# Expert blocks in another order: VectorE empties the output banks, ScalarE scales, GpSimd adds the gathered row

## The chip, the core and the metric

One NeuronCore of a Trainium2 chip runs the whole program in one launch. The metric is the time on the device in microseconds (us). The engines are TensorE (PE), VectorE (DVE), ScalarE (ACT), GpSimd (POOL) and SyncE (SP, which here only issues transfers). They run side by side, each through its own list of instructions in the order written, and wait for each other by semaphores.

## What is computed

A perceiver layer over x of 128 x 32 rows of 512: cross attention, self attention, and a mixture of four experts, each an attention of 16 heads over the rows routed to it. The change lies in the last part alone:

```python
for e in range(e_total):
    member = (top2 == e).any(-1)
    w_tok = jnp.where(member, probs[..., e], 0.0)
    order = jnp.argsort((~member).astype(jnp.int32), axis=-1, stable=True)
    xg = jnp.take_along_axis(x, order[..., None], axis=1)
    ...
    q = (xg @ wq[e] + bq[e]).reshape(b, s, h, hd)   # k, v alike
    att = jnp.einsum('bqhd,bkhd->bhqk', q, k) * sm_scale
    att = jax.nn.softmax(jnp.where(validg[:, None, None, :], att, -1e9), axis=-1)
    y = jnp.einsum('bhqk,bkhd->bqhd', att, v).reshape(b, s, d)
    y = y @ wo[e] + bo[e]
    out = out.at[bidx, order].add(wg[..., None] * y)
```

Each row of x is a member of two experts. So each output row is x + the sum of two terms w (y Wo + bo).

## The kernel before

The program has two norm phases, the cross and the self attention, and `moe_phase`, the expert phase, which is the last. The rows routed to an expert stand together in memory and are worked off in 35 blocks of 256 rows (BLOCKS), each of two tiles of 128 rows (j = 0 and 1). The code is unrolled by Python: for each engine one loop `for s in range(BLOCKS)` writes out its instructions, and the order in that text is the order on the engine. Nothing else sets it.

TensorE is the same before and after the change. In block s it computes the products (keys `k`, queries `q`, values `v`) of block s + 1, in chunks of one PSUM bank each, the output product `o` of tile 1 of block s - 1 and of tile 0 of block s, and between the chunks the attention of block s: for each tile `scores` (into four banks `e_bank_s`), four `turn`s (transposes of the exponentials through the bank `e_bank_t`), `sums` (probabilities times values, into `e_bank_o`) and `turn_sums`. A product in full precision is three passes, hi x hi, hi x lo and lo x hi. The order of the chunks in a block is k0, k1, q0, v0, o0, q1, v1, o1, and they take the two banks `e_bank_k` in turn: k1 writes the bank that o1 of the block before was written to, v1 that of o0. So a chunk waits until the one two before it has been emptied (`s_k_free`). `project_at(s, j)` names the chunk with the output product of tile j of block s: o1 of block s for tile 0, o0 of block s + 1 for tile 1.

VectorE: `shift` takes the maximum of a bank of scores and writes scores minus maximum to `e_ex`, `total_of` sums the exponentials, `turned` with r = 3 copies one of the four transposed banks, `normalise` and `output` empty `e_bank_o`, `codes` and `settings` prepare masks, weights of the rows (`wt`) and row numbers (`put`), and `add_bias(s, j)` adds wt x bo to the gathered output rows x[j].

ScalarE: `exp`, the copies `turned` of the other three transposed banks, `keys`, `queries`, `values` (which empty the product banks), `w_hi` and `rows_hi` (the hi parts of weights and rows), `output_hi` (the hi part of the attention output) and `result(s, j)`, which empties the output bank, scaled by wt, to y[j].

GpSimd: `w_lo`, the remainders of the weights (`e_w`, L2165), `output_lo`, the remainder of the attention output (L2191), `rows_in`, the gather of the output rows so far (L2174), `rows_out`, the add y + x (L2183) and the scatter of the rows (L2185). The gather waits for both scatters of the block before, since two experts may own the same row.

SyncE's queue loads weights (`load_w`, which waits for GpSimd's remainder of the weight before), rows, codes and biases (`load_bo`), stores the values (`store_v`) and loads them again as rows for `sums` (`load_v`, L2084).

Of the kernel before, what the change touches and what calls it, by code (L numbers as in the profile page):

```python
# [20 lines left out]
ALU = mybir.AluOpType  # L21
ACT = mybir.ActivationFunctionType
X = mybir.AxisListType.X

P = 128
BATCH = 128
LQ = 32
D = 512
# [3 lines left out]
HG = P // DH  # L32
# [334 lines left out]
def due(eng, s, value):  # L367

    if not isinstance(value, int) or value > 0:
        eng.wait_ge(s, value)  # L370
# [1481 lines left out]
def moe_phase(nc, scale, w_d, bias_d, bo_d, comp_d, tab_d, exp_d, v_d, out_d):  # L1852
# [54 lines left out]
    def project_at(s, j):  # L1907

        return chunk_at[(s, ("o", 1)) if j == 0 else (s + 1, ("o", 0))]
# [7 lines left out]
    with ExitStack() as ctx:  # L1917
# [18 lines left out]
        ot = sb("e_ot", [P, C, P])  # L1936
        oth = [sb(f"e_oth{k}", [P, C, P], F32R) for k in range(2)]
        x = [sb(f"e_x{b}", [P, D]) for b in range(2)]
        y = [sb(f"e_y{b}", [P, D]) for b in range(2)]
        ident = sb("e_ident", [P, P])  # L1940
        mk = sb("e_mk", [P, TB + 1, HG, META])
# [54 lines left out]
        s_v_out = [sem(f"e_s_v_out{b}") for b in range(2)]  # L1996
        s_vw_in = [sem(f"e_s_vw_in{b}") for b in range(2)]
        s_x_in = [sem(f"e_s_x_in{b}") for b in range(2)]
        s_xb = sem("e_s_xb")
        s_y = sem("e_s_y")  # L2000
        s_y_out = [sem(f"e_s_y_out{b}") for b in range(2)]

# [7 lines left out]
        def wait_free(eng, at):  # L2010

            bank, u = at
            eng.wait_ge(s_k_free[bank], u + 1)

        @block.sync
        def _(sp):
# [11 lines left out]
                sp.dma_start(raw[m][:], w_d[e, m]).then_inc(s_w_in[m], 16)  # L2028

            def load_bo(e, s):  # L2030
                due(sp, s_xb, TB * (s - 1))
                sp.dma_start(bo[s % 2][:], bo_d[e].broadcast_to([P, D])).then_inc(s_bo_in[s % 2], 16)

            def load_rows(at, n):
# [112 lines left out]
        def _(pool):  # L2147
# [13 lines left out]
            def w_lo(n, m, k):  # L2161

                pool.wait_ge(s_w_hi, 2 * split_at[n, m] + k + 1)
                part = part_of(m, k)
                nc.gpsimd.tensor_tensor(w[m][1][part], raw[m][part], w[m][0][part].bitcast(F32),  # L2165
                                        ALU.subtract).then_inc(s_w_split, 1)
# [11 lines left out]
            def rows_out(s, j):  # L2178

                m = s * TB + j  # L2180
                wait_free(pool, project_at(s, j))
                pool.wait_ge(s_xb, m + 1)
                nc.gpsimd.tensor_tensor(y[j][:], y[j][:], x[j][:], ALU.add).then_inc(s_y, 1)  # L2183
                pool.wait_ge(s_y, m + 1)
                nc.gpsimd.indirect_dma_start(out_d, bass.IndirectOffsetOnAxis(ap=put[s % 2][:, j:j + 1], axis=0),  # L2185
                                             y[j][:], None, bounds_check=TOK - 1, oob_is_err=False)\
                    .then_inc(s_y_out[j], 16)
# [8 lines left out]
            for s in range(BLOCKS):  # L2196
                more = s + 2 <= LAST
                if s > 0:
                    output_lo(s * TB - 1)
                    rows_out(s - 1, 0)  # L2200
                if more:
                    for k in range(2):
                        w_lo(s + 2, KQ, k)
                output_lo(s * TB)
                for k in range(2):
                    w_lo(s, OQ, k)
                if s > 0:
                    rows_out(s - 1, 1)
                else:
                    pool.wait_ge(s_zero_out, 32)  # L2210
                if more:
                    for k in range(2):
                        w_lo(s + 2, QQ, k)
                rows_in(s, 0)
                rows_in(s, 1)
                if more:
                    for k in range(2):
                        w_lo(s + 2, VQ, k)
# [199 lines left out]
        def _(act):  # L2418
# [19 lines left out]

            def result(s, j):

                bank, u = project_at(s, j)
                act.wait_ge(s_k[bank], u + 1)
                act.wait_ge(s_wt, 2 * s + 2)
                due(act, s_y_out[j], 16 * s)
                nc.scalar.activation(y[j][:], bank_k[bank][:], ACT.Copy, scale=wt[s % 2][:, j:j + 1])\  # L2445
                    .then_inc(s_k_free[bank], 1)

            def keys(n, i):

# [78 lines left out]
                rows_hi(1, i)  # L2528
            for k in range(2):
                w_hi(1, QQ, k)  # L2530
            for r in range(HG):
                exp(0, r)
            for k in range(2):
                w_hi(1, VQ, k)
# [1 line left out]
            for s in range(BLOCKS):  # L2536
                n = s + 1
                going = s < LAST
                more = s + 2 <= LAST
                if s > 0:  # L2540
                    result(s - 1, 0)
                turned(s, 0, 0)
                if s > 0:
                    output_hi(s - 1, 1)
                turned(s, 0, 1)
                if going:
                    keys(n, 0)
                turned(s, 0, 2)
                if going:
                    keys(n, 1)  # L2550
                if more:
                    w_hi(s + 2, KQ, 0)
                    w_hi(s + 2, KQ, 1)
                exp(s * TB + 1, 0)
                exp(s * TB + 1, 1)
                if going:
                    queries(n, 0)
                exp(s * TB + 1, 2)
                exp(s * TB + 1, 3)
                if going:  # L2560
                    values(n, 0)
                output_hi(s, 0)

                if s > 0:
                    result(s - 1, 1)
                turned(s, 1, 0)
                w_hi(s, OQ, 0)
                turned(s, 1, 1)
                if going:
                    queries(n, 1)  # L2570
                w_hi(s, OQ, 1)
                turned(s, 1, 2)
                if more:
                    w_hi(s + 2, QQ, 0)
                if going:
                    values(n, 1)
                if more:
                    rows_hi(s + 2, 0)
                if going:
                    exp(n * TB, 0)  # L2580
                    exp(n * TB, 1)
                if more:
                    rows_hi(s + 2, 1)
                if going:
                    exp(n * TB, 2)
                    exp(n * TB, 3)
                if more:
                    w_hi(s + 2, QQ, 1)
                    w_hi(s + 2, VQ, 0)
                    w_hi(s + 2, VQ, 1)  # L2590
            output_hi(LAST, 1)
            result(LAST, 0)
# [3 lines left out]
        def _(dve):  # L2596
# [86 lines left out]

            def add_bias(s, j):

                dve.wait_ge(s_x_in[j], 16 * s + 16)
                dve.wait_ge(s_wt, 2 * s + 2)
                dve.wait_ge(s_bo_in[s % 2], 16 * (s // 2) + 16)
                nc.vector.scalar_tensor_tensor(out=x[j][:], in0=bo[s % 2][:], scalar=wt[s % 2][:, j:j + 1],  # L2689
                                               in1=x[j][:], op0=ALU.mult, op1=ALU.add).then_inc(s_xb, 1)  # L2690

            dve.wait_ge(s_const, 4)
            small(nc.vector.tensor_reduce(isone[:], isone4[:], X, ALU.add), s_own, 1)
# [20 lines left out]
            for s in range(BLOCKS):  # L2714
# [1 line left out]
                going = s < LAST  # L2716
                more = s + 2 <= LAST
                if s > 0:
                    for j in range(TB):
                        add_bias(s - 1, j)  # L2720
                turned(s, 0, HG - 1)
                for r in range(HG):
                    shift(s * TB + 1, r)
                    if r == 1:
                        normalise(s, 0)
                output(s, 0)
                for r in range(HG):
                    total_of(s * TB + 1, r)
                if going:
                    edges(n)  # L2730
                    codes(n)
                settings(s)

                turned(s, 1, HG - 1)
                if going:
# [81 lines left out]
```

## Time and profile before

| | |
|---|---|
| median of 3 runs | 3590.56 us (3590.11 to 3600.09) |
| profiled execution | 3598.14 us, span of its trace 3596.4 us |
| mean granted clock of TensorE | 0.939 |
| TensorE busy | 3166.4 us, 88% of the span |
| VectorE busy | 1898.1 us, 53% |
| ScalarE busy | 1607.5 us, 45% |
| GpSimd busy | 1610.6 us, 45% |

Busy is the time in which the engine worked on an instruction; waiting for a semaphore and issuing a transfer don't count for it. A matmul's end is modelled, so neighbouring matmul groups overlap by 0.1 to 0.2 us in the timeline. "Idle before, <-releaser" is the engine's idle time ahead of an instruction and what ended it; "issue" means that the profile shows nothing that it waited for.

### The profile page before, as it was taken

The numbers are of one execution on the slowest core, as the hardware profiler recorded it, in microseconds if no ns is written. First come the engines' busy times: TensorE is split into PE (matmuls) and PEld (weight loads), VectorE is DVE, ScalarE is ACT, GpSimd is POOL, SyncE is SP. The second block draws the span as 40 slices with busy tenths as digits, with TensorE's granted clock in tenths as the row PEclk, the third lists the DMA queues.
The fourth block names the chain that finished last, engine by engine and source line by source line (L and its number), as shares of the span: only waits on it lengthen the run. The fifth ranks groups of instructions, "written<-read, shape, count | busy, mean of one in ns | idle before, by whom it ended". The sixth has DMA issues, their size and how long they took to land. (4 is left out here: it accounts for less than half of the span.)

```text
span 3596.4 us, 102907 instructions
## 1 busy us (share of the span) xinstructions
PE 3166.4 (88%) x40987; PEld 2581.9 (72%) x40987; DVE 1898.1 (53%) x3868; ACT 1607.5 (45%) x3285; POOL 1610.6 (45%) x1238
## 2 busy tenths in 40 slices
PE   8619999999999995999998488888888888888887
PEld 6517777777777774778777477777777777777776
DVE  5105454545454543566666365555555655555555
ACT  3214444444444442322221355555555555555553
POOL 1002222222222222455555365666666666666664
PEclk9759999999999997999999699999999999999998
DMA  4592121212121212122212554555555555555551
GB/s 152 202 346 63 54 63 54 63 54 63 54 63 54 62 55 75 47 81 69 106 59 76 183 185 163 175 171 177 167 187 182 176 179 185 180 178 174 178 174 62
DMA packets 279580, 448.64 MB, mean 125 GB/s; under 512 B 94979, under 2 KB 160644, under 8 KB 260614
## 3 DMA queue, kind: packets, MB, share of 16 engines
q1 hardware_dynamic: 240070, 341.59, 29.7%
q10 hardware_dynamic: 22912, 51.72, 3.8%
q0 software_dynamic: 16320, 51.40, 3.7%
q8 instruction: 202, 3.31, 0.4%
q14 instruction: 76, 0.62, 0.1%
HBM read 328.52 MB, written 119.22 MB: 124 GB/s over the span
## 5 line engine op out<-in xcount | busy, mean ns | idle before, releaser
L2165 POOL TENSOR_TENSOR e_w<-e_raw,e_w 128x1024 fp32r<-128x1024 f32 x274 | 648.9, 2381 | 294.2 <-ACT e_w L2437 291.7
L2247 PE MATMUL e_bank_k<-e_xt,e_w 128*128 128x256 f32 x3360 | 508.7, 306 | 4.6 <-issue 2.6
L2247 PEld LDWEIGHTS e_bank_k<-e_xt,e_w 128*128 128x128 f32 x3360 | 463.1, 208 | 14.2 <-issue 8.9
L630 PE MATMUL c_bank_k<-c_cth,c_wk 128*128 128x512 f32 x1536 | 415.4, 412 | 0.8 <-DVE c_vend L923 0.8
L630 PE MATMUL c_bank_k<-c_wv,c_cth 128*128 128x512 f32 x1536 | 414.0, 411 | 0.0
L791 ACT ACTIVATE c_probs<-c_bank_s,c_negmax 128x257 f32<-128x257 f32 x512 | 236.8, 473 | 332.5 <-DVE c_negmax L877 240.6
L2494 ACT ACTIVATE e_ex<-e_ex 128x512 f32<-128x512 f32 x280 | 176.6, 632 | 361.3 <-DVE e_ex L2653 361.3
L871 DVE COPY c_v<-c_bank_k 128x512 f32<-128x512 f32 x256 | 177.1, 692 | 292.2 <-PE c_bank_k L630 290.2
L630 PEld LDWEIGHTS c_bank_k<-c_cth,c_wk 128*128 128x128 f32 x1536 | 271.5, 190 | 82.4 <-issue 26.4
L630 PEld LDWEIGHTS c_bank_k<-c_wv,c_cth 128*128 128x128 f32 x1536 | 269.9, 189 | 80.2 <-issue 26.0
L2328 PE MATMUL e_bank_t<-e_ident,e_ex 128*128 128x128 f32 x1120 | 189.7, 297 | 148.8 <-ACT e_pt L2500 144.1
L580 POOL TENSOR_TENSOR c_tail<-c_vl,c_probs 128x128 f32<-128x128 f32 x128 | 52.1, 407 | 552.2 <-ACT c_probs L791 552.2
L2437 ACT ACTIVATE e_w<-e_raw 128x1024 fp32r<-128x1024 f32 x274 | 278.6, 1055 | 2.1 <-DMA e_raw<-w 2.1
L2328 PEld LDWEIGHTS e_bank_t<-e_ident,e_ex 128*128 128x128 f32 x1120 | 138.9, 151 | 181.1 <-issue 173.9
L563 POOL TENSOR_TENSOR c_cth<-c_ct,c_cth 128x1024 fp32r<-128x1024 f32 x64 | 153.0, 2391 | 239.5 <-ACT c_cth L773 239.5
L2689 DVE SCALAR_TENSOR_TENSOR e_x<-e_bo,e_wt,e_x 128x512 f32<-128x512 f32 x70 | 111.8, 1630 | 264.1 <-DMA e_x<-out,e_put 264.0
L2265 PE MATMUL e_bank_k<-e_w,e_xt 128*128 128x512 f32 x840 | 239.0, 422 | 1.8 <-issue 1.7
L778 ACT ACTIVATE c_kt<-c_bank_k,c_bias 128x512 f32<-128x512 f32 x256 | 176.3, 689 | 137.1 <-PE c_bank_k L630 136.2
L662 PE MATMUL c_bank_t<-c_ident,c_probs 128*128 128x128 f32 x1024 | 154.5, 274 | 91.8 <-ACT c_probs L791 90.4
L2651 DVE TENSOR_REDUCE e_negmax<-e_bank_s 128x4 f32<-128x512 f32 x280 | 190.9, 682 | 70.9 <-PE e_bank_s L2317 70.5
L2265 PE MATMUL e_bank_k<-e_w,e_oth 128*128 128x512 f32 x840 | 225.3, 411 | 2.2 <-POOL e_oth L2191 2.2
L662 PEld LDWEIGHTS c_bank_t<-c_ident,c_probs 128*128 128x128 f32 x1024 | 127.6, 141 | 127.3 <-ACT c_probs L791 91.1
(251 smaller groups left out, 5944.3 us busy)
## 6 DMA issues: line engine op xcount, KB each, us to landing
e_raw<-w SPq DMA_DIRECT2D x140, 1024.0 KB, 5.3
rows_scratch<-c_pad ACTq DMA_DIRECT2D x4, 9520.0 KB, 32.1
e_vw<-values_scratch SPq DMA_DIRECT2D x140, 256.0 KB, 3.4
c_ct<-ctx_t SPq DMA_DIRECT2D x128, 256.0 KB
e_xr<-rows_scratch SPq DMA_DIRECT2D x35, 512.0 KB, 7.2
values_scratch<-e_vs SPq DMA_DIRECT2D x70, 256.0 KB, 5.8
e_bo<-bias_o SPq DMA_DIRECT2D x35, 256.0 KB, 7.2
n_x<-x SPq DMA_DIRECT2D x8, 1024.0 KB, 5.5
```

Source lines behind the costliest of these rows:

```text
L630: last = nc.tensor.matmul(bank_k[k][:], lhs, rhs, start=(c == 0 and q == 0), stop=(c == CC - 1 and q == 2))
L662: last = nc.tensor.transpose(bank_t[:, r * P:(r + 1) * P], probs[j % 2][:, r, u * P:(u + 1) * P], ident[:])
L778: nc.scalar.activation(kt[b][:, g, :, 0:LM], bank_k[k][:].rearrange("p (s k) -> p s k", s=PAIR), ACT.Identity, bias=bias[:, 1, g:g + 1]).t ...
L791: nc.scalar.activation(probs[b][:, r, :], bank_s[r][:, 0:LK], ACT.Exp, bias=negmax[b][:, r:r + 1], accum_out=total[b][:, r:r + 1]).then_in ...
L871: nc.vector.tensor_copy(v[b][:, s, u, :], bank_k[k][:]).then_inc(s_k_free[k], 1)
L2165: nc.gpsimd.tensor_tensor(w[m][1][part], raw[m][part], w[m][0][part].bitcast(F32), ALU.subtract).then_inc(s_w_split, 1)
L2247: last = nc.tensor.matmul(bank_k[bank][:, part * NB:(part + 1) * NB], w[m][a][:, c, g * P:(g + 1) * P], xt[d][:, c, :], start=(c == 0 and ...
L2265: last = nc.tensor.matmul(bank_k[bank][:], lhs[a][:, c, cols], w[m][d][:, c, :], start=(c == 0 and q == 0), stop=(c == C - 1 and q == 2))
L2328: last = nc.tensor.transpose(bank_t[:, g * P:(g + 1) * P], ex[:, r, g, :], ident[:])
L2437: nc.scalar.activation(w[m][0][part], raw[m][part], ACT.Copy).then_inc(s_w_hi, 1)
L2494: nc.scalar.activation(ex[:, r], ex[:, r], ACT.Exp, scale=scale).then_inc(s_exp, 1)
L2651: nc.vector.tensor_reduce(negmax[:, r, :], bank, X, ALU.max, negate=True).then_inc(s_max, 1)
```

## The change

Who does what with an output bank: before, ScalarE wrote y = wt x bank, VectorE wrote x = x + wt x bo beside it, and GpSimd added y + x. After, VectorE writes z = bank + bo to a new buffer and then frees the bank, ScalarE writes y = wt x z, and GpSimd adds y + x with x as gathered. VectorE no longer waits for the gather; GpSimd does, in `rows_out`.

And the order is changed on three engines. On ScalarE, `exp(.., 3)` of the next block's first tile and `result` move behind the first `turned`, the second halves of `w_hi` go between the exponentials, and `result` and `output_hi` of the second half move behind the first and second `turned`. On VectorE the second `add_bias` moves from the block's start to behind `settings`, and `output` ahead of the last `shift`. On GpSimd `rows_out(s - 1, 0)` moves down to stand with `rows_out(s - 1, 1)`, and `output_lo` goes between the two OQ weight remainders.

```diff
             def load_bo(e, s):
-                due(sp, s_xb, TB * (s - 1))
+                due(sp, s_z, TB * (s - 1))
...
             def rows_out(s, j):
                 m = s * TB + j
-                wait_free(pool, project_at(s, j))
-                pool.wait_ge(s_xb, m + 1)
+                pool.wait_ge(s_x_in[j], 16 * s + 16)
+                pool.wait_ge(s_scaled, m + 1)
                 nc.gpsimd.tensor_tensor(y[j][:], y[j][:], x[j][:], ALU.add).then_inc(s_y, 1)
...
             def result(s, j):
-                bank, u = project_at(s, j)
-                act.wait_ge(s_k[bank], u + 1)
+                act.wait_ge(s_z, s * TB + j + 1)
                 act.wait_ge(s_wt, 2 * s + 2)
                 due(act, s_y_out[j], 16 * s)
-                nc.scalar.activation(y[j][:], bank_k[bank][:], ACT.Copy, scale=wt[s % 2][:, j:j + 1])\
-                    .then_inc(s_k_free[bank], 1)
+                nc.scalar.activation(y[j][:], z[j][:], ACT.Copy, scale=wt[s % 2][:, j:j + 1]).then_inc(s_scaled, 1)
...
             def add_bias(s, j):
-                dve.wait_ge(s_x_in[j], 16 * s + 16)
-                dve.wait_ge(s_wt, 2 * s + 2)
+                bank, u = project_at(s, j)
+                dve.wait_ge(s_k[bank], u + 1)
                 dve.wait_ge(s_bo_in[s % 2], 16 * (s // 2) + 16)
-                nc.vector.scalar_tensor_tensor(out=x[j][:], in0=bo[s % 2][:], scalar=wt[s % 2][:, j:j + 1],
-                                               in1=x[j][:], op0=ALU.mult, op1=ALU.add).then_inc(s_xb, 1)
+                due(dve, s_scaled, TB * (s - 1) + j + 1)
+                nc.vector.tensor_tensor(z[j][:], bank_k[bank][:], bo[s % 2][:], ALU.add).then_inc(s_z, 1)
+                dve.wait_ge(s_z, s * TB + j + 1)
+                dve.sem_inc(s_k_free[bank], 1)
...
                 if s > 0:
-                    for j in range(TB):
-                        add_bias(s - 1, j)
+                    add_bias(s - 1, 0)
                 turned(s, 0, HG - 1)
                 for r in range(HG):
                     shift(s * TB + 1, r)
                     if r == 1:
                         normalise(s, 0)
-                output(s, 0)
+                    if r == 2:
+                        output(s, 0)
...
                 settings(s)
+                if s > 0:
+                    add_bias(s - 1, 1)
```

ScalarE from the last rows of one block to the first keys of the next, before. `e_ex` is an exponential, `e_w_0` a hi part of a weight, `e_pt` the copy of a transposed bank, `e_y` the result.

```order
L2489 ACTIVATE e_xt<-e_bank_t 128x512
L2494 ACTIVATE e_ex<-e_ex 128x512 x2
L2489 ACTIVATE e_xt<-e_bank_t 128x512
L2494 ACTIVATE e_ex<-e_ex 128x512 x2
L2437 ACTIVATE e_w_0<-e_raw 128x4x256
L2437 ACTIVATE e_w_0<-e_raw 128x1024 x2
L2445 ACTIVATE e_y<-e_bank_k,e_wt 128x512
L2500 ACTIVATE e_pt<-e_bank_t 128x512
L2509 ACTIVATE e_oth<-e_ot 128x512
L2500 ACTIVATE e_pt<-e_bank_t 128x512
L2462 ACTIVATE e_kt<-e_bank_k,e_bias_qk 128x256
```

And the same stretch now.

```order
L2489 ACTIVATE e_xt<-e_bank_t 128x512
L2494 ACTIVATE e_ex<-e_ex 128x512
L2439 ACTIVATE e_w_0<-e_raw 128x4x256
L2494 ACTIVATE e_ex<-e_ex 128x512
L2489 ACTIVATE e_xt<-e_bank_t 128x512
L2439 ACTIVATE e_w_0<-e_raw 128x1024
L2494 ACTIVATE e_ex<-e_ex 128x512
L2439 ACTIVATE e_w_0<-e_raw 128x1024
L2500 ACTIVATE e_pt<-e_bank_t 128x512
L2494 ACTIVATE e_ex<-e_ex 128x512
L2446 ACTIVATE e_y<-e_z,e_wt 128x512
L2500 ACTIVATE e_pt<-e_bank_t 128x512
```

Before, four exponentials, three weight copies and the result stood ahead of the first bank copy; now three exponentials and three weight copies do, each weight copy behind an exponential, and the fourth exponential and the result stand between the first bank copy and the second.

VectorE from the code masks of a block to the transposed bank of its second tile, and then the start of the next block, now. `e_z` is the new add.

```order
L2639 CAST e_codes_q<-e_bank_o 128x256
L2618 TENSOR_TENSOR e_wt<-e_mt,e_tb 128x8
L2620 CAST e_put<-e_mt 128x2
L2622 TENSOR_REDUCE e_wt<-e_wt 128x2
L2692 TENSOR_TENSOR e_z<-e_bank_k,e_bo 128x512
L2668 COPY e_pt<-e_bank_t 128x512
```

```order
L2659 TENSOR_REDUCE e_total<-e_ex 128x4 x4
L2662 RECIPROCAL e_inv<-e_total 128x16
L2692 TENSOR_TENSOR e_z<-e_bank_k,e_bo 128x512
L2668 COPY e_pt<-e_bank_t 128x512
L2653 TENSOR_REDUCE e_negmax<-e_bank_s 128x4
```

At the block's start, behind the reciprocal, there stood two bias adds of `e_x`; now one add of `e_z` stands there and one in the middle of the block.

GpSimd's queue over one block, before.

```order
L2191 TENSOR_TENSOR e_oth<-e_ot,e_oth 128x512
L2183 TENSOR_TENSOR e_y<-e_y,e_x 128x512
L2185 DMA out<-e_y,e_put 4096x512
L2165 TENSOR_TENSOR e_w_1<-e_raw,e_w_0 128x4x256 x2
L2191 TENSOR_TENSOR e_oth<-e_ot,e_oth 128x512
L2165 TENSOR_TENSOR e_w_1<-e_raw,e_w_0 128x1024 x2
L2183 TENSOR_TENSOR e_y<-e_y,e_x 128x512
L2185 DMA out<-e_y,e_put 4096x512
L2165 TENSOR_TENSOR e_w_1<-e_raw,e_w_0 128x4x256 x2
L2174 DMA e_x<-out,e_put 128x512 x2
L2165 TENSOR_TENSOR e_w_1<-e_raw,e_w_0 128x1024 x2
```

And now.

```order
L2193 TENSOR_TENSOR e_oth<-e_ot,e_oth 128x512
L2167 TENSOR_TENSOR e_w_1<-e_raw,e_w_0 128x4x256 x2
L2167 TENSOR_TENSOR e_w_1<-e_raw,e_w_0 128x1024
L2193 TENSOR_TENSOR e_oth<-e_ot,e_oth 128x512
L2167 TENSOR_TENSOR e_w_1<-e_raw,e_w_0 128x1024
L2185 TENSOR_TENSOR e_y<-e_y,e_x 128x512
L2187 DMA out<-e_y,e_put 4096x512
L2185 TENSOR_TENSOR e_y<-e_y,e_x 128x512
L2187 DMA out<-e_y,e_put 4096x512
L2167 TENSOR_TENSOR e_w_1<-e_raw,e_w_0 128x4x256 x2
L2176 DMA e_x<-out,e_put 128x512 x2
L2167 TENSOR_TENSOR e_w_1<-e_raw,e_w_0 128x1024 x2
```

The add and scatter of the first tile moved from the head of the queue to just ahead of those of the second, and both stand ahead of the QQ weight remainders (128x4x256 x2) and the gathers.

## Rows read from the trace of the kernel before

**Rows 1.** Windows: each engine's busy us (instructions), then PEclk, DMA share, GB/s.

```profile
2160.00:3560.00 1400.00, 1223.74 (x14783) 1069.01 (x14789) 813.21 (x1401) 758.22 (x1322) 890.01 (x504) 0.94 0.53 174
2862.00:2865.00 3.00, 3.00 (x16) 3.00 (x15) 0.00 (x0) 1.64 (x5) 2.97 (x3) 0.50 0.96 385
2206.50:2209.50 3.00, 3.00 (x10) 2.40 (x9) 1.49 (x3) 0.63 (x1) 0.47 (x1) 0.50 0.00 0
3308.50:3316.00 7.50, 5.24 (x62) 4.14 (x62) 4.62 (x8) 3.03 (x6) 4.66 (x2) 1.00 0.11 38
```

**Rows 2.** Waits of TensorE, 2160 to 3560 us: us in total, times, longest.

```profile
PE e_bank_t L2328 <- ACT e_pt L2500: 131.2, 66, 3.5
```

**Rows 3.** Timeline of TensorE: start us, us, line, [idle before it <-releaser].

```profile
2205.73 1.86 PE L2265 MATMUL e_bank_k<-e_w,e_xt 128*128 128x512 f32 x5 [1.71 <-issue]
...
2837.59 0.60 PE L2328 MATMUL e_bank_t<-e_ident,e_ex 128*128 128x128 f32 x4
...
2844.19 0.63 PE L2328 MATMUL e_bank_t<-e_ident,e_ex 128*128 128x128 f32 x4 [0.62 <-ACT e_pt L2500]
...
2848.06 2.06 PE L2340 MATMUL e_bank_o<-e_vw,e_pt 128*64 128x32 f32 x64
...
2853.79 1.60 PE L2247 MATMUL e_bank_k<-e_xt,e_w 128*128 128x256 f32 x12
...
2855.59 1.67 PE L2247 MATMUL e_bank_k<-e_xt,e_w 128*128 128x256 f32 x12
2860.70 0.63 PE L2328 MATMUL e_bank_t<-e_ident,e_ex 128*128 128x128 f32 x4 [3.45 <-ACT e_pt L2500]
...
2867.95 0.42 PE L2308 MATMUL e_bank_s<-e_codes_k,e_codes_q 26*64 26x512 bf16 x8
...
2877.09 0.41 PE L2288 MATMUL e_bank_o<-e_ident,e_mk 128*128 128x128 f32 x2 [0.60 <-DVE e_ot L2681]
...
3310.06 1.12 PE L2340 MATMUL e_bank_o<-e_vw,e_pt 128*64 128x32 f32 x32 [1.69 <-issue]
```

**Rows 4.** Timeline of ScalarE at the start of that block.

```profile
2856.57 2.93 ACT L2437 ACTIVATE e_w<-e_raw 128x1024 fp32r<-128x1024 f32 x3
...
2859.98 0.58 ACT L2500 ACTIVATE e_pt<-e_bank_t 128x512 f32<-128x512 f32 x1
```

**Rows 5.** Timeline of VectorE, the same block and its ends.

```profile
2838.28 0.16 DVE L2618 CAST e_put<-e_mt 128x2 uint32<-128x2 f32 x1
...
2847.54 0.69 DVE L2651 TENSOR_REDUCE e_negmax<-e_bank_s 128x4 f32<-128x512 f32 x1 [1.99 <-PE e_bank_s L2317]
...
2858.40 0.25 DVE L2660 RECIPROCAL e_inv<-e_total 128x16 f32<-128x16 f32 x1
2866.52 3.23 DVE L2689 SCALAR_TENSOR_TENSOR e_x<-e_bo,e_wt,e_x 128x512 f32<-128x512 f32 x2 [7.87 <-DMA e_x<-out,e_put]
...
2881.21 0.16 DVE L2618 CAST e_put<-e_mt 128x2 uint32<-128x2 f32 x1
...
2925.26 0.16 DVE L2618 CAST e_put<-e_mt 128x2 uint32<-128x2 f32 x1
```

**Rows 6.** Groups of VectorE, 2160 to 3560 us: xcount | busy us, mean ns | idle.

```profile
L2689 DVE SCALAR_TENSOR_TENSOR e_x<-e_bo,e_wt,e_x 128x512 f32<-128x512 f32 x64 | 103.2, 1648 | 247.1 <-DMA e_x<-out,e_put 246.9
...
L2681 DVE TENSOR_TENSOR e_ot<-e_bank_o,e_bias_v 128x512 f32<-128x512 f32 x64 | 43.6, 681 | 1.9 <-PE e_bank_o L2349 1.9
```

**Rows 7.** Groups of GpSimd, 2160 to 3560 us.

```profile
L2165 POOL TENSOR_TENSOR e_w<-e_raw,e_w 128x1024 fp32r<-128x1024 f32 x248 | 587.7, 2382 | 238.8 <-ACT e_w L2437 236.5
...
L2185 POOL DMA_INDIRECT out<-e_y,e_put x64 | 65.1, 1018 | 53.6 <-POOL e_y L2183 52.4 <-issue 1.1
```

**Rows 8.** Line 2183 by itself: duration ns min/median/max.

```profile
L2183 POOL TENSOR_TENSOR e_y<-e_y,e_x x70: 1250/1292/1814, 2108.3 to 3589.9; 128x512 f32<-128x512 f32 x70
```

**Rows 9.** Timeline of SyncE's queue, the load of value rows.

```profile
2883.43 0.99 SPq L2084 DMA_DIRECT2D e_vw<-values_scratch  x2
```

**Rows 10.** Line 2084 by itself: from issue to landing.

```profile
DMA to landing us min/median/max: 2.5/3.4/8.3
```

More of the change, by code:

```diff
@@ L1938, in moe_phase @@
         x = [sb(f"e_x{b}", [P, D]) for b in range(2)]
+        z = [sb(f"e_z{b}", [P, D]) for b in range(2)]
         y = [sb(f"e_y{b}", [P, D]) for b in range(2)]
@@ L1998, in moe_phase @@
         s_x_in = [sem(f"e_s_x_in{b}") for b in range(2)]
-        s_xb = sem("e_s_xb")
+        s_z = sem("e_s_z")
+        s_scaled = sem("e_s_scaled")
         s_y = sem("e_s_y")
@@ L2199, in _ @@
                     output_lo(s * TB - 1)
-                    rows_out(s - 1, 0)
                 if more:
@@ L2203, in _ @@
                         w_lo(s + 2, KQ, k)
+                w_lo(s, OQ, 0)
                 output_lo(s * TB)
-                for k in range(2):
-                    w_lo(s, OQ, k)
+                w_lo(s, OQ, 1)
                 if s > 0:
+                    rows_out(s - 1, 0)
                     rows_out(s - 1, 1)
@@ L2530, in _ @@
                 w_hi(1, QQ, k)
-            for r in range(HG):
+            for r in range(HG - 1):
                 exp(0, r)
@@ L2539, in _ @@
                 more = s + 2 <= LAST
+                turned(s, 0, 0)
+                exp(s * TB, HG - 1)
                 if s > 0:
                     result(s - 1, 0)
-                turned(s, 0, 0)
+                turned(s, 0, 1)
                 if s > 0:
                     output_hi(s - 1, 1)
-                turned(s, 0, 1)
                 if going:
@@ L2561, in _ @@
                     values(n, 0)
-                output_hi(s, 0)
+                turned(s, 1, 0)
+                w_hi(s, OQ, 0)
                 if s > 0:
                     result(s - 1, 1)
-                turned(s, 1, 0)
-                w_hi(s, OQ, 0)
                 turned(s, 1, 1)
@@ L2570, in _ @@
                     queries(n, 1)
+                output_hi(s, 0)
+                turned(s, 1, 2)
                 w_hi(s, OQ, 1)
-                turned(s, 1, 2)
                 if more:
@@ L2580, in _ @@
                     exp(n * TB, 0)
+                if more:
+                    w_hi(s + 2, QQ, 1)
+                if going:
                     exp(n * TB, 1)
@@ L2583, in _ @@
                     rows_hi(s + 2, 1)
+                    w_hi(s + 2, VQ, 0)
                 if going:
                     exp(n * TB, 2)
-                    exp(n * TB, 3)
                 if more:
-                    w_hi(s + 2, QQ, 1)
-                    w_hi(s + 2, VQ, 0)
                     w_hi(s + 2, VQ, 1)
```

## The prediction

> **What bounds the kernel now.** I read, in this order: the windows table for the expert phase, the waits of TensorE, the timelines of one block on each engine, and the groups of VectorE and GpSimd. In the windows table [rows 1] TensorE is busy 1223.7 of 1400 us, the others at most 890: it is the bound, and what can be won is its idle time and its slow clock. Of its waits one stands out: the softmax transposes wait 131.2 us in 66 cases for ScalarE's copies of the bank before [rows 2], that is twice in each of about 33 blocks, once 3.45 and once 0.62 us. The reader is to see in TensorE's timeline of a typical block [rows 3] the long one: the second transpose of the block stands at 2860.70 after 3.45 us idle. ScalarE's timeline [rows 4] says why: behind the last exponential it ran three weight copies from 2856.57 on (2.93) and then the result scaling, before the bank copy that TensorE needed, at 2859.98. The short one is at 2844.19, and a third, 0.60, ahead of the code transposes at 2877.09, left by VectorE's output. VectorE is in this stretch idle for 7.87 us for the gathered rows [rows 5]; TensorE waits elsewhere meanwhile, so it costs little now. Two e_put casts, one block apart, give the block: 2881.21 - 2838.28 = 42.93 us [rows 5].
>
> **The change, part by part,** in the time of that block.
>
> *ScalarE's order at the block's start.* The weight copies go between the exponentials, where ScalarE is idle until VectorE's next shift, and the first bank copy comes right behind the third exponential. The first transpose ends near 2855.6, the copy takes 0.58 [rows 4], so the second transpose is free at about 2856.2 and the 3.45 us wait goes. What is late next? The products of keys, second chunk, write the bank that holds the previous block's output, which so far ScalarE emptied and which VectorE empties now. In VectorE's order this stands behind the four shifts, the totals and the reciprocal, which starts at 2858.40, 10.9 us after the scores ended [rows 5]. The new add starts at about 2858.6 and takes one instruction. For its duration the nearest row is the add of the value bias, PSUM and SBUF in, SBUF out, the same shape: 681 ns; the removed bias add has a mean of 1648 [rows 6]. These are the ends, 0.68 and 1.65; I take 0.68, because source and shape are the same, and about 0.15 for the semaphores. The bank is free at 2859.45. TensorE would like it after the first chunk ends (2857.26) and a transpose (0.36): 2857.6. So 3.45 becomes 1.85: 1.6 us gained. At the higher price of the add the gain is 0.6.
>
> On the difference between the two rows the Trainium skill has a rule: "GPSIMD Engine Reference" (the table of specifications) says that GpSimd shares its SBUF interfaces with VectorE, with contention for VectorE instructions that have two SBUF inputs. The removed instruction has two, the new one has one, the other being a bank of PSUM. By the rule the add takes the 0.68 us; without it one could carry 1.65 over, and the sum would be 33 x 1.0 = 32 us worse. The trace agrees so far as 681 and 1648 ns stand beside each other.
>
> The result scaling follows on ScalarE (2859.3 to 2859.9), with the second bank copy queued behind it (to 2860.5). The third transpose comes, with the shifted keys chunk, at 2860.9, so this wait is just covered; if the cover goes (an add 1 us slower), it costs what the add is late, already priced.
>
> *TensorE's clock.* After the 3.45 us it runs at 0.50 of the clock, the lower level of 1.2 GHz, in 2862 to 2865 [rows 1]. A chunk with its transpose takes 1.80 at full clock (2853.79 to 2855.59); from 2860.70 to the scores at 2867.95 there are three such pairs, 5.4 us, and they took 7.25: 1.85 lost [rows 3]. Some blocks have a longer slow stretch, which I put at 0.35 more in the mean (an estimate: the next block, 2881.21 to 2925.26, has the same waits and takes 44.05 instead of 42.93; about a third of the blocks are such ones) [rows 5]. Will 1.85 us of waiting bring the same? Of four waits of 1.7 to 1.8 us in the trace three were followed by the half clock; one of each kind: after 1.71 us at 2205.73 the clock is 0.50, after 1.69 us at 3310.06 it is 1.00 [rows 1, 3]. So I keep 3/4 of 1.85, 1.4, and the gain is 1.85 + 0.35 - 1.4 = 0.8 us, with the ends 0 and 2.2.
>
> *The second half of the block.* The first bank copy there no longer stands behind output_hi and result, and the third no longer behind a weight copy (2.93 / 3 = 0.98) but behind the shorter output_hi. The wait of 0.62 shrinks to nearly nothing. Against it, result now waits on VectorE's second add, which comes behind codes and settings: I reckon it done 2.2 us behind the end of the first transpose, so the second bank copy ends at 3.3 us, and the third transpose follows at 3.4, where the dense order has it at about 3.3. From the first transpose to the last: 5.5 us, where 2837.59 to 2844.19 is 6.6 [rows 3]; of the 1.1 I count 0.9. Ends: 0.3 (a little more wait for the add) and 1.0 (dense).
>
> *output before the last shift on VectorE.* The code transposes wait no longer for it: 0.60, and the shifts themselves begin 1.0 us earlier behind the scores, since VectorE no longer does the two bias adds there. 0.7 gained. The price: the last exponential, and values(n, 0) behind it on ScalarE, come 0.7 later, and with them the store of the values and the load of value rows for the block's second sums. That load is issued at 2883.43 [rows 9]; the sums start 7.6 us later by the row of the block before (2848.06 + 42.93 = 2890.99) [rows 3]. It takes 3.4 in the median and 8.3 at most [rows 10]. The shorter block and the later store take some 2.3 of this, and 5.3 are left: the median is covered, the slow landings not. I allow 0.2 us per block.
>
> *GpSimd.* Both output adds and both scatters now stand ahead of the QQ weight remainders: (1.29 + 0.84 + 1.02) x 2 = 6.3 us in a row, from an add of 1292 ns in the median, a gap of 53.6 / 64 and an issue of 1018 ns [rows 7, 8]. From the OQ remainder's end near 2847.2 this puts the second QQ remainder (2382 ns each) at 2858.2. SyncE's load of value rows for the next first sums, queued behind it, is thus no later; the sums come 3.4 earlier, at 2867.6. Issued by 2859.8, the load lands by 2868.1 at the longest. GpSimd's sum per block, 8 x 2.38 + 2 x 1.29 for output_lo + 2 x 3.15 + 2 x 1.35 for the gathers' issues, is 30.6 of 38 us: covered. The gather has most of a block to land, since only GpSimd's add wants it; that the long VectorE wait goes is worth nothing in itself beyond the above.
>
> *The rest.* One instruction more at the very end, + 0.7 once. The last block, which has no weight copies, and the first half block change little; I put them at 0 together with it.
>
> **The sum.** 1.6 + 0.8 + 0.9 + 0.7 - 0.2 = 3.8 us per block, times 33 = 125 us. The profiled execution took 3598.1 (span 3596.4 and 1.7 around it): 3473. The median of the runs shown is 3590.6, 7.5 lower, and the others reach from 3590.1 to 3600.1; set against the median it is 3590.6 - 125 = 3466. I predict 3467.
>
> **Rivals.**
> *The clock holds.* The shorter wait is no longer followed by the half clock. The wait at 3310.06 speaks for it, 2205.73 against it. Another 1.4 us per block, 46 us: 3421.
> *Late value rows.* The stores and loads are late at TensorE's sums, because the block is shorter, the gathers, scatters and weight loads lie closer, and DMA is at 0.53 of its time already [rows 1]. The maximum of 8.3 us speaks for it, the median of 3.4 against. At 1.5 us per block with the clock falling each time (0.4), 63 us less gain: 3529.
> *The long wait stays,* taken over whole by another of ScalarE's duties or by the bank (the add at 1.65 and held by bo or the reciprocal): only the later terms, 0.9 + 0.7, remain, 53 us: 3538.
> *Slower: GpSimd's line holds the value rows.* SyncE stands with the first half's value rows behind the second QQ remainder, and that behind two adds and two scatters. By the median landing there are some 4.4 us of slack (2859.8 + 3.4 to 2867.6). From 4.4 + 3.8 = 8.2 us of extra delay in that line the change loses; adds at 1.8 us instead of 1.29 [rows 8] give 1.0, scatters twice as long 2.0, so it needs more than the rows show. At 10 us it would be 33 x 1.8 = 59 us slower: 3650.
>
> **Chances.** Forecast 0.56 (its own range 3440 to 3500), clock holds 0.13, late value rows 0.20, long wait stays 0.06, slower 0.04, and 0.01 for no difference. 0.3%, about 11 us, is what a measurement of this kernel can tell from no change. Faster 0.95, same 0.01, slower 0.04. The range: from the clock case, 3420, to the late rows, 3532.
>
> **What would show it.** Right: no wait of the second transpose on ScalarE's bank copy; in its place one of about 1.9 us ahead of the second keys chunk, ended by VectorE's new add; that add near 0.68 us, starting behind the reciprocal; code transposes without wait; e_put casts about 39 us apart; a clock mean over the phase still below 1. Wrong: sums that wait for more than 0.5 us in most blocks; a GpSimd busy without a gap; an add above 1 us; or a bank wait above 3 us.

## The result

The changed kernel takes 3433.47 us in the median of 4 runs (3428.63 to 3440.24), beside 3595.32 of the kernel before in its runs: a ratio of 0.9543, 95% interval [0.9506, 0.9581]. It is faster by 162 us. In the traces the span goes from 3596.4 to 3426.9 us, 169.5 less.

The windows of the changed kernel show the expert phase and three microseconds behind the wait that is left; columns as in [rows 1].

```profile
2160.00:3400.00 1240.00, 1161.60 (x14840) 1016.51 (x14839) 758.91 (x1402) 761.40 (x1322) 880.26 (x506) 0.99 0.59 195
2798.00:2801.00 3.00, 3.00 (x27) 3.00 (x27) 0.00 (x0) 3.00 (x8) 2.67 (x3) 1.00 1.01 314
```

TensorE is busy for 1161.6 of 1240 us, 94% where it was 87%, and its clock is 0.99 in place of 0.94. DMA went from 0.53 to 0.59 of its time. What TensorE waits for now:

```profile
PE e_bank_k L2249 <- DVEq L2694: 50.4, 31, 1.7
PE e_bank_o L2342 <- issue: 11.8, 10, 2.6
PE e_bank_t L2330 <- ACT e_pt L2500: 9.0, 9, 3.9
```

The wait of [rows 2] is all but gone: the transposes that waited 131.2 us for ScalarE's copies wait for 9.0, and 8.4 of that is in the last blocks, behind 3340. In its place stands one wait per block for line 2694, where VectorE frees the output bank. TensorE's timeline at the start of a block shows it; these rows answer to 2848.06 to 2867.95 of [rows 3]:

```profile
2786.56 2.06 PE L2342 MATMUL e_bank_o<-e_vw,e_pt 128*64 128x32 f32 x64
...
2794.08 1.67 PE L2249 MATMUL e_bank_k<-e_xt,e_w 128*128 128x256 f32 x12
2795.59 0.60 PE L2330 MATMUL e_bank_t<-e_ident,e_ex 128*128 128x128 f32 x4
2797.80 1.68 PE L2249 MATMUL e_bank_k<-e_xt,e_w 128*128 128x256 f32 x12 [1.61 <-DVEq L2694]
2799.32 0.60 PE L2330 MATMUL e_bank_t<-e_ident,e_ex 128*128 128x128 f32 x4
...
2803.14 0.42 PE L2310 MATMUL e_bank_s<-e_codes_k,e_codes_q 26*64 26x512 bf16 x8
...
2811.40 0.38 PE L2290 MATMUL e_bank_o<-e_ident,e_mk 128*128 128x128 f32 x2
```

The second transpose (2795.59) follows its chunk without a gap; the chunk behind it waits 1.61 us; and all after it runs at full speed, 1.68 us for a chunk, where the kernel before had 2.44:

```profile
2861.09 2.44 PE L2247 MATMUL e_bank_k<-e_xt,e_w 128*128 128x256 f32 x12
```

From the sums of a second tile (2786.56) to the scores (2803.14) it is 16.6 us, where it was 19.9. The code transposes at 2811.40 no longer wait. VectorE's timeline gives the reason of the wait, and the ends of the block:

```profile
2778.45 0.16 DVE L2620 CAST e_put<-e_mt 128x2 uint32<-128x2 f32 x1
...
2794.41 2.45 DVE L2659 TENSOR_REDUCE e_total<-e_ex 128x4 f32<-128x512 f32 x4
2796.89 0.25 DVE L2662 RECIPROCAL e_inv<-e_total 128x16 f32<-128x16 f32 x1
2797.06 0.63 DVE L2692 TENSOR_TENSOR e_z<-e_bank_k,e_bo 128x512 f32<-128x512 f32 x1
...
2816.49 0.16 DVE L2620 CAST e_put<-e_mt 128x2 uint32<-128x2 f32 x1
```

The new add stands behind four totals and a reciprocal, ends at 2797.69, and TensorE goes on 0.11 us later. The block is 2816.49 - 2778.45 = 38.04 us, where it was 42.93 [rows 5].

The groups of the engines whose work changed (mean ns behind the comma, idle after it), answering to [rows 6 to 8]:

```profile
L2185 POOL TENSOR_TENSOR e_y<-e_y,e_x 128x512 f32<-128x512 f32 x64 | 82.4, 1287 | 1.0
...
L2446 ACT ACTIVATE e_y<-e_z,e_wt 128x512 f32<-128x512 f32 x64 | 46.3, 724 | 85.0 <-DVE e_z L2692 84.8
...
L2692 DVE TENSOR_TENSOR e_z<-e_bank_k,e_bo 128x512 f32<-128x512 f32 x64 | 42.3, 660 | 0.0
```

### The profile page after: what moved, and what is told of

Read it like the earlier page. It is cut to its first block and busy times, and to the rows that moved or that the text cites. A ratio compares the mean times of both kernels' runs of the same rounds, so it can differ in the third digit from the quotient of the medians.

```text
span 3426.9 us, 102977 instructions
## 1 busy us (share of the span) xinstructions
PE 3099.0 (90%) x40987; PEld 2523.7 (74%) x40987; DVE 1836.5 (54%) x3868; ACT 1611.0 (47%) x3285; POOL 1597.1 (47%) x1238
## 5 line engine op out<-in xcount | busy, mean ns | idle before, releaser
L2249 PE MATMUL e_bank_k<-e_xt,e_w 128*128 128x256 f32 x3360 | 468.3, 289 | 55.0 <-DVEq L2694 53.0
L2249 PEld LDWEIGHTS e_bank_k<-e_xt,e_w 128*128 128x128 f32 x3360 | 422.1, 190 | 72.3 <-DVEq L2694 60.9
L2668 DVE COPY e_pt<-e_bank_t 128x512 f32<-128x512 f32 x70 | 48.4, 692 | 283.4 <-PE e_bank_t L2330 283.4
L2655 DVE TENSOR_TENSOR e_ex<-e_bank_s,e_negmax 128x512 f32<-128x512 f32 x280 | 193.5, 691 | 9.6
L1312 PE MATMUL a_bank_p<-a_xn,a_w 128*128 128x512 f32 x768 | 193.6, 404 | 1.4 <-DVE a_xn L1648 1.4
```

Of the source, the lines that this page charges most:

```text
L1312: last = nc.tensor.matmul(bank_p[k][:], lhs, rhs, start=(c == 0 and n == 0), stop=(c == C - 1 and n == 2))
L2249: last = nc.tensor.matmul(bank_k[bank][:, part * NB:(part + 1) * NB], w[m][a][:, c, g * P:(g + 1) * P], xt[d][:, c, :], start=(c == 0 and ...
L2655: nc.vector.tensor_tensor(ex[:, r], bank, bc_last(negmax[:, r, :], P), ALU.add).then_inc(s_shift, 1)
```

## The experiments

Every kernel ran against the kernel before on the same chip, and the ratios compare the two. The chips differ a little (the kernel before takes 3595 us on one, 3599 and 3602 on others), so a difference of medians between two experiments is good to a few us.

**order_only.** The kernel before with ScalarE's new order and nothing else:

```diff
+                turned(s, 0, 0)
+                exp(s * TB, HG - 1)
                 if s > 0:
                     result(s - 1, 0)
-                turned(s, 0, 0)
...
                 if going:
                     exp(n * TB, 0)
+                if more:
+                    w_hi(s + 2, QQ, 1)
+                if going:
                     exp(n * TB, 1)
```

The excerpt leaves out the block's second half, where ScalarE's order is the new one too.

> Kernel before with nothing but ScalarE's new order (weight copies between the exponentials, first bank copy ahead of the last exponential and the result, the second half's order too); roles, VectorE and GpSimd as before. Theory A (the order of ScalarE is what pays, the roles little): the 3.45 us wait goes, the bank is emptied by ScalarE about 1.6 us earlier than VectorE empties it now, but VectorE's two bias adds behind the gather delay the shifts of the second tile by about 1.7 us and the late output leaves 0.6: about 38.8 us per block, 3440 to 3475 us. Rival B (without the new roles VectorE stands for the gathered rows as before and TensorE waits for it): at least 41 us per block, 3530 us or more.

Measured: 3507.2 us, ratio 0.9744 [0.9715, 0.9774], 95 us below the kernel before on the same chip (3602). Neither number was right; the mechanism of B is there in half. The 3.45 us wait is gone, but VectorE stands for the gathered rows, and TensorE behind it. The waits of this kernel on TensorE, its window, and its timelines (one block):

```profile
PE e_bank_o L2340 <- DVE e_pt L2668: 67.7, 29, 4.4
PE e_bank_o L2288 <- DVE e_ot L2683: 8.8, 8, 1.1
PE e_bank_t L2328 <- ACT e_pt L2500: 5.6, 29, 0.2
```

```profile
2160.00:3340.00 1180.00, 1097.89 (x13452) 962.78 (x13452) 725.72 (x1256) 689.98 (x1205) 815.61 (x461) 0.94 0.58 191
```

```profile
2755.27 2.59 DVE L2691 SCALAR_TENSOR_TENSOR e_x<-e_bo,e_wt,e_x 128x512 f32<-128x512 f32 x2 [6.13 <-DMA e_x<-out,e_put]
2757.78 0.68 DVE L2668 COPY e_pt<-e_bank_t 128x512 f32<-128x512 f32 x1
```

```profile
2754.74 1.70 PE L2247 MATMUL e_bank_k<-e_xt,e_w 128*128 128x256 f32 x12
2758.51 2.06 PE L2340 MATMUL e_bank_o<-e_vw,e_pt 128*64 128x32 f32 x64 [2.08 <-DVE e_pt L2668]
```

VectorE waits 6.13 us for the gather, does its two bias adds (2.59) and only then copies the fourth transposed bank, for which the sums wait 2.08 us. In the kernel before the same 7.87 us [rows 5] cost next to nothing (3.7 us in 4 waits ahead of the sums, 2160 to 3500), since TensorE was late by its own wait. The clock gains nothing either: it stays at 0.94, for by the clock records 23 of the 32 waits of 1.9 us and more ahead of the sums are followed by the half clock, mostly for 6.8 us. So the order alone gives 95 of the 162 us, as long as VectorE keeps the gathered row.

**roles_only.** The kernel after with the orders of before:

```diff
-                turned(s, 0, 0)
-                exp(s * TB, HG - 1)
                 if s > 0:
                     result(s - 1, 0)
+                turned(s, 0, 0)
...
-                    if r == 2:
-                        output(s, 0)
+                output(s, 0)
```

> Kernel after with the orders of before on ScalarE and GpSimd and the output behind the last shift, so only the roles are new (VectorE adds the bias and frees the bank, ScalarE scales, GpSimd adds the gathered row; the second add stands behind settings, since its bank is not full earlier). Theory A: the 3.45 us wait of the second transpose stays, nothing is gained, and in the second half ScalarE's result waits with three bank copies behind it for the add behind settings, about 0.9 us more per block: 3590 to 3625 us. Rival B (VectorE's freedom from the gather is what pays): 3540 us or less, and the wait at the second transpose shrinks.

Measured: 3620.33 us, ratio 1.0045 [1.0020, 1.0069]. Theory A: the wait at the second transpose of the block stays (TensorE's waits for bank copies are 80, the longest 3.5 us). In the second half the second transpose waits 0.97 us, where there was one wait of 0.62 [rows 3]; that ScalarE's result, which waits for VectorE's add, is the reason is read from the order of the instructions:

```profile
PE e_bank_t L2330 <- ACT e_pt L2500: 132.6, 80, 3.5
```

```profile
2840.88 0.63 PE L2330 MATMUL e_bank_t<-e_ident,e_ex 128*128 128x128 f32 x4 [0.97 <-ACT e_pt L2500]
```

The roles alone lose 18 us (7 to 25 by the interval), ScalarE's order alone wins 95, both against the kernel before on the same chip, everything together 162: on top of the order the rest of the change is worth about 70 us, though the roles without the order gain nothing. The rest is the roles, the earlier `output` and GpSimd's order; output_late and gpsimd_old below each take one of the last two back.

**output_late.** The kernel after with one line moved back:

```diff
-                    if r == 2:
-                        output(s, 0)
+                output(s, 0)
```

> Kernel after with VectorE's output behind the last shift of the second tile, as before. Theory: the code transposes wait 0.6 us again and nothing else changes: 3445 to 3460 us, that is 12 to 26 above after. Rival: the values are stored 0.7 us earlier, the value rows land earlier, and the time is that of after within 5 us.

Measured: 3461.13 us, ratio 0.9611 [0.9592, 0.9630], 28 above after (24 by the ratios): the theory, 1 us above its upper edge. The typical block is 38.95 us, 0.91 longer, with the code transposes waiting 0.7 again:

```profile
PE e_bank_o L2290 <- DVE e_ot L2683: 14.2, 20, 0.7
```

**delay1 and delay2.** Is the half clock a matter of the length of the wait? The kernel after with one or two idle adds (to a tile that is not read) ahead of the first add; the code is delay1's, delay2 has `range(2)` and `2 * s`:

```diff
                 due(dve, s_scaled, TB * (s - 1) + j + 1)
+                if j == 0 and s < LAST:
+                    for i in range(1):
+                        small(nc.vector.tensor_tensor(junk[:], bank_k[bank][:], bo[s % 2][:], ALU.add),
+                              s_junk, 1 * s + i + 1)
```

> Kernel after with one more VectorE add of the same kind (bank plus bias, to a tile that nobody reads) and its semaphore ahead of the first add of a block: the bank comes free about 0.85 us later, so the wait of 1.61 us becomes about 2.5. Theory H (the clock holds through single waits of this length in otherwise dense work): 33 x 0.85 = 28 us more, 3455 to 3470 us, half clock in no more blocks than in the kernel after. Rival F (my prediction's step: a wait of about 2 us is followed by the half clock in three of four cases): another 30 to 45 us, 3490 to 3510.

> The same with two more adds: a wait of about 3.4 us, as long as the one in the kernel before. Theory H1 (the length of the single wait decides, and 3.4 is long enough): half clock in nearly every block as before, 33 x (1.7 + 1.9) = 119 us more than after, 3535 to 3560 us. Rival H2 (the length alone does not decide, the other waits of the block before did): half clock in less than half of the blocks, 3485 to 3520 us.

Measured: delay1 3488.43 us, ratio 0.9698 [0.9674, 0.9723]; delay2 3533.78 us, 0.9834 [0.9808, 0.9861]. The wait is 2.34 us in delay1 and 3.06 in delay2. TensorE's timeline of delay1 and the windows of both:

```profile
2839.89 2.74 PE L2251 MATMUL e_bank_k<-e_xt,e_w 128*128 128x256 f32 x12 [2.34 <-DVEq L2700]
2842.42 1.05 PE L2332 MATMUL e_bank_t<-e_ident,e_ex 128*128 128x128 f32 x4
```

```profile
2160.00:3340.00 1180.00, 1096.34 (x13538) 966.35 (x13537) 709.03 (x1302) 701.76 (x1218) 814.04 (x464) 0.96 0.58 193
2840.30:2843.00 2.70, 2.70 (x14) 2.70 (x14) 0.00 (x0) 2.32 (x7) 2.67 (x2) 0.50 0.96 385
```

```profile
2160.00:3340.00 1180.00, 1078.49 (x13127) 951.70 (x13126) 707.41 (x1299) 684.36 (x1185) 789.45 (x450) 0.95 0.57 188
```

In delay1 the chunk behind the wait takes 2.74 us instead of 1.68. By the clock records of the traces the wait of 1.61 us is followed by the half clock in 0 of 32 blocks of the kernel after, the wait of 2.34 in 26 of 32, the wait of 3.06 in 32 of 32. In time: delay1 is 55 us above after, of which 33 x 0.73 = 24 are the wait itself; delay2 is 100 above, of which 33 x 1.45 = 48 are. The rest, 31 and 52, I put down to the clock. Two readings bear that out. The traces have 79 and 124 us more at half clock than the kernel after, and a stretch at half clock costs at most half its length, 39 and 62. And a typical block is 40.31 and 41.04 us, where 38.04 and the longer wait would give 38.77 and 39.49: 1.5 us for each fall. So Rival F's step is true of a wait of 2.3 us and false of one of 1.6; and H1 holds, 1 us below its lower edge, since the wait came out shorter than I had reckoned.

**gpsimd_old.** The kernel after with GpSimd's old order:

```diff
                 if s > 0:
                     output_lo(s * TB - 1)
+                    rows_out(s - 1, 0)
...
-                w_lo(s, OQ, 0)
                 output_lo(s * TB)
-                w_lo(s, OQ, 1)
+                for k in range(2):
+                    w_lo(s, OQ, k)
                 if s > 0:
-                    rows_out(s - 1, 0)
                     rows_out(s - 1, 1)
```

> Kernel after with GpSimd's order of before (the first tile's output add and scatter at the head of its queue, output_lo ahead of both OQ remainders). Theory (GpSimd's order is off the path, it has 6 to 8 us of idle time per block): the time of after within 8 us, 3425 to 3441. Rival (it is the earlier value rows that count, since only one add and scatter stand ahead of the QQ remainders and SyncE's loads behind them): 10 us or more faster. It would be slower if output_lo ahead of the OQ remainder makes the output product wait.

Measured: 3414.85 us, ratio 0.9493 [0.9469, 0.9518], 19 us below after. My theory was wrong, so both ran again together.

> The kernel after itself, to compare with gpsimd_old on one chip. In its trace the typical block is as long as that of gpsimd_old (38.04 us). Theory (the 19 us between the two jobs are TensorE's waits for nothing that the profile shows and the half clock behind them, which come more often here): again 10 to 25 us above gpsimd_old. Rival (another chip, another day): within 8 us of it.

> gpsimd_old unchanged. Theory: 10 to 25 us below after_again, 3408 to 3420. Rival: within 8 us of after_again.

Measured: after_again 3432.32 us, ratio 0.9542 [0.9521, 0.9563]; gpsimd_old_again 3413.73, 0.9475 [0.9457, 0.9493]. The difference of 19 us is real: GpSimd's new order, a part of the change, costs time. One piece can be shown, the end of the program. TensorE's last output product, in the kernel after and in gpsimd_old:

```profile
3413.22 5.46 PE L2267 MATMUL e_bank_k<-e_w,e_oth 128*128 128x512 f32 x12 [5.79 <-POOL e_oth L2193]
```

```profile
3401.44 4.58 PE L2267 MATMUL e_bank_k<-e_w,e_oth 128*128 128x512 f32 x12 [4.21 <-POOL e_oth L2193]
```

In the kernel before it waited 2.21 us there. In the last block nothing hides GpSimd's line of scatters, gathers and then output_lo. That is some 2 us of the 19. The typical block is 38.04 us long in both. Another part lies in blocks with waits for nothing that the profile shows, and half clock behind some of them: 32 blocks sum to 12 and 6 us less in the two pairs of traces. In gpsimd_old the line that stood at 11.8 us in 10 waits is

```profile
PE e_bank_o L2342 <- issue: 5.6, 8, 1.2
```

The rival's number came true, but the rival itself did not. The value rows of the first tile do land earlier ahead of their sums (2.3 us in the median, where it is 1.3 in the kernel after), but TensorE didn't wait for them: at each of these waits they had landed 1.6 us or more before it began. Why the waits are fewer stays open, and so do the 6 to 12 us of the 19 that the profiled executions don't show (their spans differ by 12.6 and 7.2).

**add_early and early_rows_first.** The wait that is left goes if the add doesn't stand behind the totals; the second kernel also puts the value rows ahead of the weights (the `load_v` lines are of early_rows_first alone):

```diff
                 if s > 0:
-                    add_bias(s - 1, 0)
...
                     shift(n * TB, 3)
+                    add_bias(s, 0)
                     for r in range(HG):
                         total_of(n * TB, r)
...
+                if n <= LAST:
+                    load_v(n, 0)
                 if s + 3 <= LAST:
                     load_w(e[s + 3], s + 3, QQ)
-                if n <= LAST:
-                    load_v(n, 0)
```

> Kernel after with VectorE's first add moved ahead of the four totals and the reciprocal of the next tile (2.65 us earlier). Theory: the 1.61 us wait ahead of the second chunk of keys goes altogether, because the output product is done before the last shift ends; block 38.04 to about 36.5 us, 3378 to 3395 us. Rival: the value rows of the first tile, which land 0.1 to 2.0 us ahead of the sums in the kernel after, become the wait instead and give back 0.5 us or more per block: 3400 to 3420 us.

> Kernel add_early with SyncE's load of the first tile's value rows put ahead of its load of the next QQ weights, which waits for GpSimd. Theory: the 0.6 to 1.1 us that the sums wait for value rows go (27.9 us in 29 cases in add_early), about 33 x 0.9 = 30 us: 3350 to 3365 us. Rival: the QQ weights or the rows' load behind them come too late then, or the next transfer takes the place: 3375 us or more.

Measured: add_early 3386.37 us, ratio 0.9410 [0.9389, 0.9431]; early_rows_first 3369.14, 0.9369 [0.9346, 0.9391]. TensorE's first wait in the one and in the other:

```profile
PE e_bank_o L2342 <- DMA e_vw<-values_scratch: 27.9, 29, 2.2
```

```profile
PE e_bank_o L2342 <- issue: 15.5, 14, 2.2
```

In add_early the theory's time came, and both mechanisms have a part: the bank wait went in whole (the shortest of the full blocks is 36.45 us, but for the last two), and the value rows took the place of 1 us of it. With the rows ahead of the weights, whose load waits for GpSimd's QQ remainder, that went too (they land 18 us or more ahead of the sums); the fastest blocks, 14 of 34, are 36.1 us and have no wait over 0.25 us. 17 us of the 30 expected came, a time between the theory and the rival. The sums' waits for nothing that the profile shows grew from

```profile
PE e_bank_o L2342 <- issue: 4.4, 7, 1.2
```

in add_early to the 15.5 us above, so they took 11 us of it. This is the lowest median of all versions, 64 us below the change; best, next, is not told apart from it.

**best.** early_rows_first with GpSimd's old order.

> early_rows_first with GpSimd's order of before: VectorE's first add ahead of the totals, the first tile's value rows ahead of the QQ weights on SyncE, one output add and scatter at the head of GpSimd's queue. Theory (what GpSimd's old order gave in gpsimd_old it gives here too): 3345 to 3362 us. Rival (with the value rows already early it gives nothing, or the head of the queue holds the OQ remainder in the shorter block): 3365 us or more.

Measured: 3375.76 us, ratio 0.9382 [0.9355, 0.9408]. The rival: on top of early_rows_first GpSimd's old order gives nothing more; the intervals of the two overlap. That it is the value rows that make the difference is not shown, since they were not what gpsimd_old gained by.

## Why the prediction was right

The forecast was 3467 in a range of 3420 to 3532; measured are 3433. Direction and mechanism held, and the sum was 37 us short. The time fell outside the forecast's own 3440 to 3500: it is that of the rival "the clock holds", which had a chance of 0.13. Term by term, per block, by the traces:

- *The long wait:* the second transpose free, the bank late by the add behind the reciprocal, TensorE's new wait 1.85 us: measured 1.61, gain 1.84 instead of 1.6. The add took 660 ns in the mean, forecast 0.68; the row of the same source and shape was the right one of the two, and not the 1648 of the removed instruction.
- *The rule of the Trainium skill* ("GPSIMD Engine Reference", the table of specifications: the SBUF interfaces are shared with VectorE, with contention for VectorE instructions with two SBUF inputs). The trace of before agrees, seen from GpSimd's side: its output add had a mean of 1454 ns and has 1287 now; the 35 that ran beside a bias add of VectorE took 1635, the 35 others 1277. On VectorE's side no run decides, since 69 of the 70 bias adds ran beside GpSimd arithmetic (736 to 5409 ns), and no run changed the operands alone.
- *The clock:* this is the term that was mis-sized. I reckoned that three of four waits would still be followed by the half clock, gain 0.8. None was. The clock over the phase is 0.99, not 0.94: in the window of before that is 0.06 x 1400 = 84 us of lost clock over 32 blocks, 2.6 each, and 0.01 x 1240 = 12 us, 0.4 each, now. So the gain was 2.2 by this estimate, and 2.0 by what the other terms leave of the measured 5.4. The rival "the clock holds" was the true case (3421 against 3433). delay1 shows how near it was: 0.7 us more wait and 26 of 32 blocks fall. The price of one fall was too high as well, 1.85 in the prediction: from the second transpose to the scores it took 7.25 us, but the same stretch without its wait takes 2803.14 - 2795.59 - 1.61 = 5.9 now and not 5.4, so 1.3 was lost there, and 1.5 in delay1. The two errors pull in opposite directions.
- *The second half:* 2837.59 to 2844.19 was 6.6 us; from first to last transpose it is 2782.69 - 2776.78 = 5.9 now, gain 0.7 instead of 0.9. VectorE's second add holds ScalarE's result a little, as reckoned.

```profile
2776.78 0.60 PE L2330 MATMUL e_bank_t<-e_ident,e_ex 128*128 128x128 f32 x4
...
2782.69 0.63 PE L2330 MATMUL e_bank_t<-e_ident,e_ex 128*128 128x128 f32 x4
```

- *output ahead of the last shift:* 0.9 instead of 0.7, shown by output_late, which gives it back.
- *Late value rows:* nothing of the 0.2; they still landed in time. In add_early, 1.6 us earlier, those of the first tile did not. The prediction gave them 4.4 us of slack by the median landing of 3.4 us [rows 10]. But that median is of two kinds: in the trace of before the last rows of a first tile land 6.7 us after their issue, those of a second tile 2.9. In the kernel after the first tile's have 1.3 us of slack in the median. The time came out right here, and the margin did not.
- *GpSimd and the end:* called covered, and 0.7 for the end. GpSimd's order costs 19 us in all, by gpsimd_old. The end (from the last block's e_put to the last instruction) is 6.6 us longer, 33.0 us for 26.4; 1.6 to 1.8 of it is GpSimd's order. The rest is not taken apart: the end is 30.2 us in order_only and 32.1 in roles_only. This was a miss that the clock's gain hid.

1.84 + 2.2 + 0.7 + 0.9 = 5.6 us per block; the traces have 1416.2 - 1243.1 = 173.1 us for 32 blocks, 5.4 each. With 2.6 for the first block and 0.4 for the last, less 6.6 at the end, that is the 169.5 of the spans. That 3433 lies as near to 3467 as it does is in part luck: the clock gave 1.2 to 1.4 us per block more than forecast, some 40 us, and GpSimd's order, put at nothing, took 19.

## What to carry to other kernels

When an engine in order holds up the bound one, look first at what stands ahead of the needed instruction without being needed: here three weight copies and a scaling, 3.5 us per block. Then look for who is second: the order gave 95 us by itself and 162 with the hand-over of the gathered row and the earlier output; the hand-over alone gave less than nothing. And put what frees a bank directly behind the work that fills it, and not behind totals that TensorE doesn't wait for; that was worth another 47 us.

Before you take a median of landings, split it by the place in the block: here 3.4 us stood for 6.7 and 2.9.

A repeated wait of the matrix engine can have a second price, in clock: here about 1.5 us for each wait of 2.3 us or more, and nothing for one of 1.6. So bringing a wait down far enough pays twice.

## What was not expected of the hardware

In dense work one wait of 1.61 us per block was never followed by the half clock: 0 of 32 in the kernel after, and 0 of 160 in the traces of after and after_again, gpsimd_old and gpsimd_old_again, and output_late together. One of 2.34 us was in 26 of 32 blocks, one of 3.06 us always (32 of 32). Between them there is no sharp edge: in order_only 6 of 14 waits of 1.89 to 2.10 us were followed by it, and 17 of 18 from 2.18 us on.

The length alone does not decide. In the kernel before the wait of 3.45 us was followed by the half clock in 30 of 34 cases, fewer than the 3.06 of delay2. And in the kernel after this wait of 1.43 us, 10.6 us behind one of 1.65, was followed by it, as were 1.28, 1.39 and 1.56 at the same place of other blocks; one of 1.04 was not.

```profile
2575.12 1.96 PE L2342 MATMUL e_bank_o<-e_vw,e_pt 128*64 128x32 f32 x42 [1.43 <-issue]
```

ScalarE's scaling takes 724 ns from SBUF in the kernel after, where the same from PSUM took 668 in the kernel before (means of 64 instructions each). That agrees in sign with the Trainium skill, "VectorE: DVE Perf Modes", the section on the trn2 errata, whose table gives ScalarE 52 cycles more for an SBUF source, an estimate of 43 ns at 1.2 GHz; measured are 56.
